# Scores issued four at a time at every second slot instead of two at each slot

## The edit

On TensorE, the pair of score tiles at each slot is replaced by two pairs at each even slot and none at the odd ones. At an even slot `s` the pairs `s + 2` and `s + 3` are issued ahead of the slot's other products. The lists of the other engines stay as they were.

```diff
             for b in range(B):
                 def slot(s):
-                    pair(PAIRS * b + s + 2)
+
+                    if s % 2 == 0:
+                        pair(PAIRS * b + s + 2), pair(PAIRS * b + s + 3)
```

## What the kernel has to compute

```python
# attention, 16 heads of 16
x_proj = (x @ w_in.T + b_in).reshape(b, l, h, -1)
q, k, v = jnp.split(x_proj, 3, axis=-1)
att = softmax(jnp.einsum('blhd,bmhd->blmh', q, k) * scale, axis=2)
opt = jnp.einsum('blmh,blhd->blhd', att, v).reshape(b, l, d)
return opt @ w_out.T + b_out
...
# feed-forward, 8 experts that share wi and wo and differ by a lora of rank 4
top1 = argmax(softmax(x @ gate_W.T + gate_b))
inter = relu(x @ wi_W.T + wi_b + lora_of(top1))
return inter @ wo_W.T + wo_b
...
x = x + _layernorm(attention(_layernorm(x)))
x = x + _layernorm(ffn(_layernorm(x)))
```

## Where the time went without the edit

| | |
|---|---|
| median of 3 runs | 662.48 us (661.61 to 664.95) |
| profiled execution, its own time | 657.33 us |
| its span in the trace | 655.5 us |
| granted TensorE clock, mean | 0.897 of full speed |
| TensorE (PE) busy | 578.8 us, 88% |
| VectorE (DVE) busy | 499.9 us, 76% |
| ScalarE (ACT) busy | 474.7 us, 72% |
| chain that ended last, by engine | PE 54%, DVE 18%, ACT 14%, DMA 5%, POOL 4% |

### One profiled run, no edit

One profiled execution on the slowest core, in us unless ns is written; L12 is line 12 of the kernel. 1 busy time (PEld: TensorE's weight loads), 2 busy tenths in 40 slices (PEclk: granted clock), 3 DMA queues, 4 the chain that ended last, 5 costly groups with the idle time before them and its releaser, 6 DMA issues.

```text
span 655.5 us, 8497 instructions
## 1 busy us (share of the span) xinstructions
PE 578.8 (88%) x2640; PEld 376.7 (57%) x2640; DVE 499.9 (76%) x1078; ACT 474.7 (72%) x1252; POOL 181.4 (28%) x336
## 2 busy tenths in 40 slices
PE   1787899699989998999899998999899989799595
PEld 1534455456556654676476655665567647568384
DVE  3297967986978897889887997889888977864432
ACT  2298978887978787879878887978887987761120
POOL 6120002600332153205250334134320423052301
PEclk9957557957989998999999998999999988899898
DMA  6391360170006420361018100632054000000100
GB/s 231 82 242 55 96 161 2 38 198 22 1 0 153 105 65 0 99 160 64 1 43 205 44 32 1 176 81 65 0 144 115 32 1 1 1 32 1 33 1 32
DMA packets 21333, 46.17 MB, mean 70 GB/s; under 512 B 4933, under 2 KB 13253, under 8 KB 20136
## 3 DMA queue, kind: packets, MB, share of 16 engines
q1 hardware_dynamic: 21288, 45.63, 25.9%
HBM read 7.85 MB, written 4.19 MB: 18 GB/s over the span
## 4 chain that ended last, share of the span: by engine, by line
PE 54%; DVE 18%; ACT 14%; DMA 5%; POOL 4%; issue 2%; SPq 1%; POOLq 0%; DVEq 0%; ACTq 0%
PE pu L148 28%; PE ps L163 11%; ACT ps L344 8%; DVE nmax L490 7%; PE ps L148 5%; PE pu L210 5%; DVE st L520 3%; DMA xb<-in_x 2%; DMA out_y<-xb 2%; POOL xb L755 2%; POOL y L749 1%; ACT y L407 1%; DMA vo<-in_wi 1%; ACT yT L380 1%; DVE mv L525 1%
## 5 line engine op out<-in xcount | busy, mean ns | idle before, releaser
L344 ACT ACTIVATE ps<-ps,nmax 128x512 f32<-128x512 f32 x512 | 339.5, 668 | 29.0 <-DVE nmax L490 28.6
L490 DVE TENSOR_REDUCE nmax<-ps 128x1 f32<-128x512 f32 x512 | 320.1, 679 | 31.3 <-PE ps L163 31.2
L163 PE MATMUL ps<-stack 64*128 64x512 f32 x512 | 166.7, 551 | 19.2 <-ACT ps L344 13.8
L163 PEld LDWEIGHTS ps<-stack 64*128 64x128 f32 x512 | 64.2, 205 | 104.6 <-ACT ps L344 63.6
L344 ACT ACTIVATION_READ_ACCUMULATOR ps<-ps,nmax 128x1 f32 x512 | 109.9, 215 | 0.0
L740 POOL TENSOR_SCALAR nmr<-mv 128x4 f32<-128x4 f32 (+1 forms) x35 | 8.4, 240 | 341.9 <-DVE mv L525 341.9
L148 PE MATMUL pu<-yT,wi_r 128*128 128x512 f32 x348 | 98.0, 417 | 3.2 <-DVE inter L516 3.2
L148 PE MATMUL pu<-wo_r,inter 128*128 128x256 f32 x576 | 82.1, 292 | 0.0
L148 PEld LDWEIGHTS pu<-yT,wi_r 128*128 128x128 f32 x348 | 62.6, 192 | 28.3 <-issue 11.7
L148 PEld LDWEIGHTS pu<-wo_r,inter 128*128 128x128 f32 x576 | 72.2, 191 | 10.7 <-issue 10.4
L148 PE MATMUL pu<-xnT,wqk_r 128*128 128x512 f32 x192 | 59.1, 450 | 18.5 <-DVE xnT L494 18.3
(11 more groups left out here) (115 smaller groups left out, 568.3 us busy)
## 6 DMA issues: line engine op xcount, KB each, us to landing
stack<-qk SPq DMA_DIRECT2D x256, 128.0 KB, 2.5
xb<-in_x SPq DMA_DIRECT2D x8, 512.0 KB, 3.6
out_y<-xb SPq DMA_DIRECT2D x7, 512.0 KB, 2.9
xb<-in_wo SPq DMA_DIRECT2D x1, 1024.0 KB, 6.9
vo<-in_wi SPq DMA_DIRECT2D x2, 512.0 KB, 6.3
oT<-in_wqk SPq DMA_DIRECT2D x1, 512.0 KB, 4.4
out_y<-xb SPq DMA_DIRECT2D x2, 256.0 KB, 2.1
y<-in_lora SPq DMA_DIRECT2D x1, 384.0 KB
```

The source lines that it names most:

```text
L163: e.matmul(ps[i % NS][:], st[:, 0, c, t * 128:(t + 1) * 128], st[:, 1, c, :], start=True, stop=True).then_inc(scored, 1)
L344: e.activation(ps[i % NS][:], ps[i % NS][:], ACT.Exp, bias=nmax[:, i % 8:i % 8 + 1], accum_out=ssum[:, b % 2, t, h:h + 1]).then_inc(exped, 1)
L490: e.tensor_reduce(nmax[:, i % 8:i % 8 + 1], ps[i % NS][:], AX_X, ALU.max, negate=True).then_inc(maxed, 1)
```

## Expected

The prediction took TensorE as the limit over most of an element. It summed 662.5 + 7.7 (slot 6) + 2 (gate) - 2 (scores sooner) to about 670 us and took 669.5 us, range 660 to 676.

## Measured

The kernel now needs 4.8% more time.

| | before | after |
|---|---|---|
| median | 662.44 us | 695.52 us |
| span in the trace | 655.5 us | 693.4 us |
| granted TensorE clock, mean | 0.897 | 0.861 |
| TensorE (PE) busy | 578.8 us | 603.8 us |
| VectorE (DVE) busy | 499.9 us | 499.4 us |

The kernel is slower: ratio 1.0483, 95% interval 1.0443 to 1.0524, some 33 us. The instructions are the same 8497, yet TensorE was busy 25 us longer. In the kernel after, lines behind the diff have numbers higher by two (L344 is now L346).

The account below looks back on a forecast made before the run.

Parts of the forecast that it names:

- The wait at slot 6: Slot 6, before the first output projection: TensorE waits for pair 6, so the projection starts near 320.5 instead of 318.96.
- The second eviction of the projection: After slot 6: eviction moves from 324.56 to about 325.6, some 1.1 us for each of seven elements, 7.7 us.
- The wait at the gate: Slot 20: the same wait as at slot 6 in milder form, some 0.3 us an element, 2 us.
- The sum of the waits, 7.7 + 2 us: Whole kernel: 7.7 us from slot 6 over seven elements plus 2 us from the gate, added to the time.
- The 2 us to be gained by scores issued sooner: TensorE and VectorE: earlier scores fill short TensorE gaps and feed VectorE, perhaps 2 us gained.
- The strongest way to the other side: A quarter of VectorE's 31.2 us score waits goes, late projection absorbed: about 655 us; faster by over 0.5% given 0.12.

## Review

### Why the prediction was wrong

The forecast was 669.5 us, 660 to 676, and 695.52 us were measured: the direction was right, the size was not. The main cause of the loss is TensorE's clock. The second pair of an even slot waits for the exponentials of the same slot. At slot 6, ahead of the first output projection, and at slot 18, ahead of the second transpose of y, this leaves TensorE idle. Behind each of these two places, and behind TensorE's wait for xnT (the transposed input of the next element), its clock is then granted at about half for a stretch that loses up to 1.7 us.

With extra products put into these three gaps, the first output projection starting as late as before the filling, the kernel took 667.62 us: 28 of the 33 us were given back, and the clock's loss, one minus the granted clock summed over the trace, went from 95.2 to 64.1 us. It was 66.0 us before the change. The kernel before, with extra products in the one of the three gaps that it has too, became 4.9 us faster, 657.58 us. So some 23 of the 33 us go with clock that the change lost, and some 10, 667.62 against 657.58, stay when the gaps of both are filled, what the filling itself may cost among them.

- **The wait at slot 6** was seen rightly. It was put at a later start of the first output projection, by 1.5 us; in one element of the trace, the sample in all that follows, it was 1.67 (4.24 us after the first eviction of the transposed values, against 2.57).
- **The second eviction of the projection, put at 1.1 us late**, is the step that failed. (The eviction is ScalarE's read of the product out of its bank, on which VectorE's statistics, xnT and the q/k product wait.) It took the projection to last about 2.5 us as before, that is, at the clock of the rows before. With the change the clock fell from 1.00 to 0.53 in the midst of it, its second set of products took 1.97 us instead of 1.13, and the eviction came 2.86 us late. With the gaps filled it came 1.27 us late, near the forecast.
- **The low clock after the gaps was no term of the sum.** In the sample it came three times: behind slot 6, behind TensorE's wait for xnT and behind slot 18. That element, which had no low stretch before, grew by 6.05 us, and 3.99 of them were gone once the gaps were filled.
- **The wait at the gate, 0.3 us an element,** was put at the wrong place. In the sample TensorE does not wait at slot 20, ahead of the gate; it waits at slot 18, 0.93 and 0.18 us.
- **The sum of the waits, 7.7 + 2 us**, was near what is left at the full clock, 2.06 us in the sample and some 10 us in all. As one of its two places was wrong, that this came out so close is partly luck.
- **The 2 us to be gained by scores issued sooner** had no row that gives its size, and did not come: VectorE waited 31.5 us for score tiles, 31.2 before.
- **The strongest way to the other side**, that VectorE's waits for scores would shrink, failed for the same reason.

The granted clock has the two levels that the Trainium skill's page "TensorE: Matmul & The Clock Gate" gives in its Part 1, 1.2 and 2.4 GHz; the trace agrees, with 0.51 to 0.54 averaged over the low stretches and 1.00 between them. The same page of the Trainium skill tells, under "A second HAM failure mode: psum-queue depth-cycling", of a kernel whose TensorE idles briefly and often between groups of products, so that the clock goes back and forth. The trace agrees for two of the three falls: none of the waits for a PSUM bank in the sample was longer than 0.93 us. The third stands behind the 2.50 us for xnT.

That the wait is enough, without a burst of four tiles, is shown by one pair further ahead at every slot, with nothing grouped: 728.51 us, with 117.1 us of lost clock. Where the loss sits is shown by undoing parts: the move at slots 6 and 18 alone took 688.31 us, and the move at the fourteen other even slots alone 673.33 us, so two of sixteen carry most of it. The length of the waits does not set the price: TensorE waited 23.8 us for ScalarE in the first of these two and 24.9 us in the second. The lost clock goes the same way as the time: between 165 and 520 us of the traces it is 5.1 us before, 10.2 us with the fourteen, 23.9 us with the two and 25.6 us with all sixteen.

Four tiles at the odd slots, one pair less ahead, took 683.11 us. There the added waits for ScalarE were gone, but VectorE waited 86.1 us for scores, and the clock's loss was 85.5 us, so what grouping costs by itself stays open.

### What to carry to other kernels

Before work is issued earlier on an engine that runs in order, look up what it must wait for there: a wait that was over in time at its old place holds up all that stands behind it at the new one. Where TensorE is the limit, a short new gap can cost more by the clock that follows than by itself (here some 23 us against 10), so read the granted clock around each gap and not only the waits. Summing one minus the granted clock over the trace, before and after, tells in one number whether that happened; the price itself, which is less, came out only with the gaps of both kernels filled.

### What the runs showed of the hardware

TensorE's wait for xnT, some 2.3 us long, stands in the kernel before as well, and there the full clock followed it in one element, while in another the six q/k products behind the same wait took longer:

```profile
397.46 2.21 PE L148 MATMUL pu<-xnT,wqk_r 128*128 128x512 f32 x6 [2.31 <-DVE xnT L494]
```

Against 1.63 us at the full clock, that is a fall too; the clock granted from 397.5 to 401.5 us was 0.59. With the change, and with parts of it, the fall behind this wait came in nearly every element, whether the wait was 2.30 us long (the move at slots 6 and 18 alone) or 2.50 us (the move at the fourteen others). What decides whether the clock falls after a given gap is not settled by these runs. Extra products in that gap made even the kernel before faster, 657.58 us against 662.49, although they compute nothing that is used.
